# First attention: scores of the next eight heads ahead of the turns of these

### What is the reference?

```python
q, k, v = (proj(Wq), proj(Wk), proj(Wv))
a_q, a_k, a_v = Eq[rel], Ek[rel], Ev[rel]        # rel = clip(l - m, -64, 64) + 64
content = jnp.einsum('bhld,bhmd->bhlm', q, k)
rel_k = jnp.einsum('bhld,lmd->bhlm', q, a_k)
rel_q = jnp.einsum('bhmd,lmd->bhlm', k, a_q)
pos_pos = jnp.einsum('lmd,lmd->lm', a_q, a_k)
logits = (content + rel_k + rel_q + pos_pos) * scale
attn = jax.nn.softmax(logits, axis=-1)
out = jnp.einsum('bhlm,bhmd->bhld', attn, v) + jnp.einsum('bhlm,lmd->bhld', attn, a_v)
```

### What does the change do?

Scores of group g + 1 are issued before the turns of group g. The group's negative maxima get a second buffer, used by alternate groups. The first group of the next sequence is taken through all of its exponentials at the end of the loop's body, where before it was half of them. The next sequence's preparation is moved: the query projections into the scores of group 1, the keyed queries between the two turns of groups 0 and 2, the key projections and the value projection between the turns of group 1, four spread blocks into the scores of group 3, two into those of the next group 0, two between the turns of group 3. VectorE's and ScalarE's programs are put in the matching order. TensorE's loop is unrolled by 7 behind one sequence outside it, where before it was unrolled by 5.

```diff
@@ -275,7 +275,7 @@
             wq, wk = setup[:, 5376:5376 + D], setup[:, 5504:5504 + D]
             probsT = sb(st, "a_probsT", [P, LT, 2 * NLB, 2, 4, HD])
             nmax = sb(st, "a_nmax", [P, 8])
-            nbias = sb(st, "a_nbias", [P, 8])
+            nbias = sb(st, "a_nbias", [P, 2, 8])
             rsum = sb(st, "a_rsum", [P, 8])
             ymask = sb(st, "a_ymask", [P, 8, YW])
             ysum = sb(st, "a_ysum", [P, 8, VE])
@@ -454,8 +454,8 @@
             qs, ks = [("qs", 0), ("qs", 1)], [("ks", 0), ("ks", 1)]
 
             orders = {"first": ["x"] + qs + qe(0, 0) + qe(0, 1) + ks + ["v"] + kb + qe(1, 0) + qe(1, 1),
-                      "loop": (["x"] + qs + ks + ["v"] + qe(0, 0) + y(0)[:1] + qe(0, 1) + y(0)[1:] + y(1) + kb[:4]
-                               + qe(1, 0) + y(2)[:1] + qe(1, 1) + y(2)[1:] + kb[4:] + y(3)),
+                      "loop": (["x"] + qs + qe(0, 0) + qe(0, 1) + y(0) + ks + ["v"] + y(1) + kb[:4]
+                               + qe(1, 0) + qe(1, 1) + y(2) + kb[4:] + y(3)),
                       "last": y(0) + y(1) + y(2) + y(3)}
             ring_fill, ring_fills = ring_plan(orders, 2)
             ring = bank[0:2]
@@ -551,7 +551,7 @@
 
                 @block.tensor
                 def _(pe):
-                    def sequence(part, b):
+                    def sequence(part, b, before=None):
                         def room(name):
 
                             r, number = ring_fill(part, b, name)
@@ -618,22 +618,24 @@
                             lt, hg = g // 2, g % 2
                             if g == 0:
                                 pe.wait_ge(queries_ok, seq + 1)
+                            if g == 1:
+                                for i in (2, 3):
+                                    r, number = ring_fill(*before, kb[4 + i])
+                                    pe.wait_ge(ring_free[r], number + 1)
                             if lt == 0:
                                 pe.wait_ge(diag_ok, seq * 4 + 2 * hg + 2)
 
                             def between(i):
 
-                                if g == 1 and i == 0:
-                                    turn(0, 1)
                                 if part != "loop":
                                     return
                                 if g == 1 and i in (1, 2):
-                                    project_groups(ks[i - 1:i], wk_rep)
-                                if g == 1 and i == 3:
-                                    project_v()
-                                if g == 3 and i < 2:
-                                    spread_block(kb[2 + i])
-                                if g == 0:
+                                    if i == 1:
+                                        out_of("x")
+                                    project_groups(qs[i - 1:i], wq_rep)
+                                if g == 3:
+                                    spread_block(kb[i])
+                                if g == 0 and i < 2:
                                     spread_block(kb[4 + i])
 
                             o = [score[:, kq, :].rearrange("p (h m) -> p h m", h=8) for kq in range(4)]
@@ -676,15 +678,14 @@
                                                                       mt * P:(mt + 1) * P], ident[:, :])
                                 last.then_inc(turn_full, 1)
 
-                        def outputs(g, part=range(2)):
+                        def outputs(g):
 
                             pe.wait_ge(turn_out, b * 16 + 4 * g + 4)
                             lt, hh = g // 2, g % 2
 
                             if g == 0:
                                 pe.wait_ge(values_ok, LT * b + LT)
-                            for n in part:
-                                name = y(g)[n]
+                            for n, name in enumerate(y(g)):
                                 r, full = room(name)
                                 for j in range(4):
                                     for mt in range(LT):
@@ -718,46 +719,50 @@
                             scores(0, 0)
                             return
                         ahead = part == "loop"
-
-                        def outputs_and_queries(g):
-
-                            for f in range(2):
-                                if ahead:
-                                    keyed_queries(qe(g // 2, f))
-                                outputs(g, (f,))
-
                         if ahead:
                             turn_x()
+                        scores(1, b)
                         turn(0, 0)
                         if ahead:
-                            out_of("x")
-                            project_groups(qs, wq_rep)
-                        scores(1, b)
-                        outputs_and_queries(0)
+                            keyed_queries(qe(0, 0))
+                        turn(0, 1)
+                        if ahead:
+                            keyed_queries(qe(0, 1))
+                        outputs(0)
+                        scores(2, b)
                         turn(1, 0)
+                        if ahead:
+                            project_groups(ks, wk_rep)
                         turn(1, 1)
-                        scores(2, b)
+                        if ahead:
+                            project_v()
                         outputs(1)
+                        scores(3, b)
                         turn(2, 0)
                         if ahead:
-                            spread_block(kb[0])
-                            spread_block(kb[1])
+                            keyed_queries(qe(1, 0))
                         turn(2, 1)
-                        scores(3, b)
-                        outputs_and_queries(2)
-                        turn(3, 0)
-                        turn(3, 1)
+                        if ahead:
+                            keyed_queries(qe(1, 1))
+                        outputs(2)
                         if ahead:
                             for name in kb[2:4]:
                                 out_of(name)
                             scores(0, b + 1)
+                        turn(3, 0)
+                        if ahead:
+                            spread_block(kb[6])
+                        turn(3, 1)
+                        if ahead:
+                            spread_block(kb[7])
                         outputs(3)
 
                     sequence("first", 0)
-                    with pe.Fori(0, (B - 1) // 5) as i:
-                        for j in range(5):
-                            sequence("loop", i * 5 + j)
-                    sequence("last", B - 1)
+                    sequence("loop", 0, ("first", 0))
+                    with pe.Fori(0, (B - 2) // 7) as i:
+                        for j in range(7):
+                            sequence("loop", i * 7 + j + 1, ("loop", i * 7 + j))
+                    sequence("last", B - 1, ("loop", B - 2))
 
                 @block.scalar
                 def _(act):
@@ -794,7 +799,7 @@
                             act.wait_ge(bias_ok, seq * 4 + g + 1)
                             for h in range(4 * half, 4 * half + 4):
                                 row = logits[:, g // 2, 8 * (g % 2) + h, :]
-                                last = nc.scalar.activation(row, row, ACT.Exp, bias=nbias[:, h:h + 1], scale=SCALE_A)
+                                last = nc.scalar.activation(row, row, ACT.Exp, bias=nbias[:, g % 2, h:h + 1], scale=SCALE_A)
                             last.then_inc(exp_done, 1)
 
                         def turns(g, half):
@@ -826,43 +831,51 @@
                             keyed_queries(1, 1)
                             next_queries()
                             exps(0, 0, 0)
+                            exps(0, 1, 0)
                             return
                         ahead = part == "loop"
                         if ahead:
                             turned_x()
-                        exps(0, 1, b)
+                            high_parts(qs, q_next)
                         turns(0, 0)
                         if ahead:
-                            high_parts(qs, q_next)
+                            keyed_queries(0, 0)
                         turns(0, 1)
                         if ahead:
+                            keyed_queries(0, 1)
+                        exps(1, 0, b)
+                        exps(1, 1, b)
+                        turns(1, 0)
+                        if ahead:
                             high_parts(ks, k_parts)
+                        turns(1, 1)
+                        if ahead:
 
                             act.wait_ge(values_ok, LT * b + LT)
                             projected_v()
-                        for g in range(1, 4):
-                            if g == 3 and ahead:
-                                next_queries()
-                            if g == 3 and ahead:
-                                keyed_queries(1, 0)
-                            if g == 1 and ahead:
```

(72 more changed lines are left out.)

### Where does the old version spend its time?

One profiled execution on the slowest core, in us unless ns is written; L12 is line 12 of the kernel. 1 busy time (PEld: TensorE's weight loads), 2 busy tenths in 40 slices (PEclk: granted clock), 3 DMA queues, 4 the chain that ended last, 5 costly groups with the idle time before them and its releaser, 6 DMA issues. The chain is left out here.

```text
span 5159.6 us, 202579 instructions
## 1 busy us (share of the span) xinstructions
PE 4641.8 (90%) x82160; PEld 3806.8 (74%) x82160; DVE 3703.7 (72%) x7406; ACT 3408.9 (66%) x6468; POOL 3562.0 (69%) x2507
## 2 busy tenths in 40 slices
PE   6888878879999999999999999999999997788879
PEld 4767666667887788878887888788887886555557
DVE  4666666668887788878887888778877885555543
ACT  3555555547777777777777777777777775566664
POOL 3333333349999999999999999999999995222212
PEclk8999999989999999999999999999999998898889
DMA  3333333323222322232223222232223222000000
GB/s 103 90 90 90 91 91 91 91 74 82 69 69 70 86 69 69 68 88 71 68 70 86 71 69 70 73 83 69 69 71 73 69 70 49 1 0 0 0 1 17
DMA packets 500474, 339.02 MB, mean 66 GB/s; under 512 B 222560, under 2 KB 489085, under 8 KB 499214
## 3 DMA queue, kind: packets, MB, share of 16 engines
q1 hardware_dynamic: 493566, 320.55, 24.5%
q10 hardware_dynamic: 6544, 13.18, 0.8%
HBM read 60.06 MB, written 54.58 MB: 22 GB/s over the span
## 5 line engine op out<-in xcount | busy, mean ns | idle before, releaser
L1401 POOL TENSOR_TENSOR b_rnorm<-b_ss,neghalf 128x16 f32<-128x16 f32 x384 | 1119.1, 2914 | 24.2 <-DVE b_ss L1937 20.2
L1397 POOL TENSOR_TENSOR b_rot<-b_t 128x1024 f32<-128x1024 f32 x384 | 910.0, 2370 | 75.5 <-DVE b_t L1926 74.6
L1924 DVE TENSOR_TENSOR b_t<-psum,b_cosg 128x1024 f32<-128x1024 f32 x384 | 469.6, 1223 | 422.9 <-ACT b_sq L1779 416.9
L1408 POOL TENSOR_TENSOR b_qk<-b_rot,b_rnorm 128x1024 f32<-128x1024 f32 x384 | 731.6, 1905 | 42.8 <-POOL b_rnorm L1401 2.7
L1525 PE MATMUL psum<-b_w_hi,b_xT_parts 128*128 128x512 f32 x1152 | 529.4, 460 | 25.8 <-issue 17.6
L1779 ACT ACTIVATE b_sq<-psum 128x1024 f32<-128x1024 f32 x384 | 392.9, 1023 | 222.4 <-PE psum L1530 222.1
L1931 DVE TENSOR_REDUCE b_ss_floor<-b_sq 128x16 f32<-128x1024 f32 x384 | 464.4, 1209 | 0.0
L1530 PE MATMUL psum<-b_w_hi,b_xT_parts 128*128 128x512 f32 x1152 | 461.0, 400 | 0.0
L1526 PE MATMUL psum<-b_w_lo,b_xT_parts 128*128 128x512 f32 x1152 | 457.8, 397 | 1.2 <-issue 1.2
L1612 PE MATMUL psum<-shared,b_oT 128*128 128x128 f32 x3072 | 425.3, 281 | 0.8 <-ACT b_oT L1797 0.8
L1514 PE MATMUL psum<-ident,b_qk 128*128 128x128 f32 x3072 | 408.0, 276 | 10.1 <-DVE b_o L1963 9.9
(11 more groups left out here) (271 smaller groups left out, 11673.1 us busy)
## 6 DMA issues: line engine op xcount, KB each, us to landing
b_v_win<-b_v SPq DMA_DIRECT2D x2304, 65.0 KB
keyed<-shared SPq DMA_DIRECT2D x64, 768.0 KB, 4.1
b_v_win<-b_v SPq DMA_DIRECT2D x1152, 32.5 KB
a_logits<-keyed SPq DMA_DIRECT2D x128, 160.0 KB, 3.2
oa<-XR SPq DMA_DIRECT2D x1024, 2.0 KB
xcur<-X SPq DMA_DIRECT2D x111, 128.0 KB, 4.3
shared<-in_L_ffn_Wqkv_dram ACTq DMA_DIRECT2D x6, 1536.0 KB
a_logits<-keyed SPq DMA_DIRECT2D x64, 128.0 KB, 3.3
```

The costliest lines, as they stand in the source:

```text
L1397: nc.gpsimd.tensor_tensor(rot[:, i, :, :], t1[:, i, :, :], t2[:, i, :, :], ALU.add).then_inc(rot_done, 1)
L1401: nc.gpsimd.tensor_tensor(rnorm[:, i, :], ss[:, i, :], neghalf[:, :], ALU.pow).then_inc(rn_done, 1)
L1408: nc.gpsimd.tensor_tensor(qk[:, i, :, :], rot[:, i, :, :], rnorm[:, i, :, None].broadcast_to((P, 16, BD)), ALU.mult).then_inc(qk_done, 1)
L1924: nc.vector.tensor_tensor(t14, x4, tab(cosg, slice(0, BD), BD), ALU.mult)
```

### How fast was the old version?

| what | before |
|---|---|
| time, median of 3 (lowest to highest) | 5165.76 us (5158.77 to 5169.23) |
| time of the profiled execution | 5161.43 us |
| its span | 5159.6 us |
| TensorE matmul busy, whole span | 4641.8 us (90%) |
| VectorE, ScalarE, GpSimd busy, whole span | 3703.7, 3408.9, 3562.0 us |
| granted TensorE clock, mean | 0.955 |
| first attention, 300 to 500 us: TensorE, VectorE, ScalarE, GpSimd busy | 161.40, 132.78, 103.96, 64.90 us of 200 |

### What was predicted before the run?

TensorE has the largest load, with gaps from hand-overs that no single engine owns. Some 4 us net in each of 15 periods, 60 us, plus a few for fewer loop trips: 5165.8 - 63 = 5103 us, range 5050 to 5155 us.

### Did it help?

New time over old: 0.9713, so faster.

| | before | after |
|---|---|---|
| time, median | 5162.92 us (4 runs, 5158.77 to 5169.23) | 5017.91 us (4 runs, 5004.04 to 5020.43) |
| ratio to before, 95% interval | | 0.9713, 0.9692 to 0.9734 |
| profiled span | 5159.6 us | 5002.2 us |

A forecast was written before the change was run, and what follows sets the result against it.

The forecast's parts named there:

- 8 us of gaps a sequence removed: First attention, each period: of 12.5 us of TensorE gaps, about 8 us were to go, at the turns and the sequence's start.
- 4 us of new waits: First attention, each period: about 2 us at the copy of turned x plus about 2 us for ring banks.
- 4 net: First attention: gaps removed less new waits, some 4 us saved in each of 15 periods, 60 us in all.
- 5 us at the turns: Turns waiting for exponentials: the 3.03 us gap and its smaller likes were to go, an estimated 5 us a period.
- some of the 2.10 us at the turn of x: Sequence's start, where VectorE's masking of outputs frees the ring late: part of that 2.10 us gap was to go.
- that for the next x: New wait: ScalarE does all eight exponentials of the next first group before copying turned x; an estimated 2 us.
- The keys' low parts: New wait: group 1's value projection and outputs need ring banks these hold, four 0.69 us subtractions behind two additions; about 2 us.
- The change removes no arithmetic: First attention: the change only reorders work, so maxima (2.29 us) and eight exponentials (0.50 us each) run behind other matmuls.
- 52.2 us of matmuls a sequence: First attention: TensorE's busy part of each 64.74 us period, taken from 161.40 us busy of 200; the other 12.5 are gaps.
- 15 periods at 4 us: First attention: the net saving of some 4 us counted in each of 15 periods, 60 us.
- a few us for fewer trips: TensorE's loop: fewer trips were to save a few us on top of the 60 us, 63 us in all.
- The second set of maxima: First attention: a second set of negative maxima was to let VectorE go ahead of ScalarE; no separate size given.

### Why was the prediction wrong, point by point?

**The cause of the gain.** The scores of the next group stand between a group's exponentials and its turns, so TensorE no longer waits there for the hand-over to VectorE and ScalarE and back. In the 14 sequences that the traces can be compared in, TensorE's standing still fell from 12.6 to 7.8 us a sequence and its busy time, for the same matmuls, from 53.0 to 49.0 us, while its granted clock rose from 0.94 to 0.99. With this part kept, and the next sequence's work no longer spread between the half turns, the kernel took 5050.5 us, 110 us less than before; the spread brings the remaining 38 us or so. With the spread kept and the scores put back behind the turns the kernel took 5199.8 us, 36 us more than before; but that kernel also had other work moved, so it shows that the scores' place is needed, not what the spread is worth alone.

**The gaps: right mechanism, size nearly right, two errors that cancel.** Forecast were 8 us of gaps a sequence removed, 4 us of new waits, 4 net. (The terms named, 5 us at the turns and some of the 2.10 us at the turn of x, add up to 7.1 at most.) Measured are 4.9 net of waits for other engines. The 5.3 us of waits at the turns, with the 3.03 us one, went to zero, and that at the turn of x from 2.10 to 0.52 us. Of the new waits, that for the next x was sized at 2 us by walking the order by hand and is 0.26. The keys' low parts cost 1.6 us, close to the 2 us sized, but they are not new: the kernel before waited 1.87 us for them. The waits around the spread blocks grew from 0.4 to 2.0 us and were not in the sum.

**The step that failed: "The change removes no arithmetic", from which 52.2 us of matmuls a sequence were kept as a constant.** The busy time fell by 4.0 us a sequence, 57 us in 14, almost as much as the gaps did (67 us). Two low stretches of the clock (0.61 and 0.57 over four microseconds each, an estimated 3.3 us) stood in the trace of before just behind gaps, and the mean of 0.93 stood in the very row that the sum used.

**How far the clock is a cause of its own** is only partly settled. Of the 57 us of busy time, 33 went when the scores moved ahead, with the clock from 0.94 to 0.99; the other 23 went with the spread, at the same clock of 0.99, so something besides the clock shortens busy time. Filling three gaps of the kernel before with unread transposes raised the clock from 0.93 to 0.97 in a window of 200 us and brought 0.1%: the time won was lost again in waits for VectorE and ScalarE. But a low clock can cost in full in the old order too: with nine unread transposes ahead of three turns of a sequence, two neighbouring sequences with the same waits took 64.33 us at a clock of 0.97 and 68.12 us at 0.90. And with the spread kept and the scores put back, TensorE stood still as long as before, and all of the 28 us more in 14 sequences were busy time, at 0.90 instead of 0.94. Lengthening one gap of the new kernel by 3.4 us cost 64 us, about 17 more than the gaps themselves. So what a low stretch costs depends on whether a wait stands behind it that would be there anyway. No run held the new order at the old clock with nothing else changed, so a split of the gain between order and clock stays open.

**The last sequence was not counted apart.** The sum had 15 periods at 4 us. The last sequence has nothing to cover its waits; the new order in that one alone shortened the end of the attention by 17.1 us in the trace (5148.0 us, 12 less, in the time).

**The loop** ("a few us for fewer trips") was about right in size, as far as can be told: five more trips cost 9 us in the time, within the noise, and 18.6 us in the trace, so one less saves an estimated 2 to 4.

**The second set of maxima** was expected to let VectorE go ahead. With one set and an explicit wait the kernel took 5018.4 us, against 5017.9: no use of it can be seen within some 10 us.

The sum by what was measured: about 8.8 us in 14 sequences (123 us), the stretch from the last turn of x to the second layer 26 us, the start 3 us, which is 152 of the 157 us between the two profiled spans; the other 5 us lie behind the attention, where nothing was changed.

### What carries over to other kernels?

When a change takes gaps out of TensorE's queue, look at the granted clock behind each gap: busy time is not a constant, here it shrank with the gaps, and the row that gives the busy share gives the clock too. Ask of every loop what its last iteration does, which has no next one to hide behind. And don't count on a filled gap to pay: here the clock's gain was lost at the next waits while the order that caused the gaps stayed.

### What did the runs show of the hardware?

- The clock fell behind gaps of 2.10 and 0.77 us and of 1.87 us, but not behind one of 3.03 us in the same sequence. With the first gap filled, low stretches appeared elsewhere, one of them behind the 3.03 us gap: the clock depends on more than the gap just before.
- Two neighbouring sequences with the same matmuls and waits ran at a mean clock of 0.97 and 0.90 and took 64.33 and 68.12 us.
- The jump back at the end of TensorE's loop let it stand still for 4.8 us in the profile of after. Five more such jumps made the attention 18.6 us longer in the trace (3.7 us each) and the kernel 9 us slower in the time, where the intervals overlap.
